# One layout of 40 expert blocks, and both weightings of a unit read in its first step

## The edit

Layer 0's rows have one layout. It has 40 blocks: 32 for the 4,096 rows and one more for each of the 8 experts. The tokens of the first 12 tiles fill whole blocks of it first (at least 17); what is left of each expert after its last full block is put ahead of that expert's rows of the last four tiles, behind `filled` blocks. So blocks from 17 on, and groups from 4 on, wait for the last four tiles. The steps for those tiles are no longer one per block but bunched: one ahead of the loop, then 4, 1, 3, 3 and 2 after blocks 0, 2, 3, 5 and 6; their scatters stand at blocks 11 to 13 rather than 17 to 24, and a group is transposed when the group before it has two blocks left, not at that group's first block.

In the second attention both weightings of a unit (`both_weighted`, into `yb` and a new buffer `yb2`) are taken in the first of its two steps, after which the bank counts as read; the second step splits both. In the first three blocks of that attention the plan's steps go to evenly spaced slots, without those in which diagonal score tiles are corrected.

The core of the diff:

```diff
 TILES = ((0, NT - TC), (NT - TC, NT))
-def most_blocks(tiles):
-    return (2 * P * tiles + E0 * (P - 1)) // P
-BLOCKS = ((0, most_blocks(NT - TC)), (most_blocks(NT - TC), most_blocks(NT - TC) + most_blocks(TC)))
-NBLK = BLOCKS[1][1]
+NBLK = 2 * S // P + E0
+NFULL = -(-(2 * P * (NT - TC) - E0 * (P - 1)) // P)
+NHELD = 2 * (NT - TC) + E0
+BLOCKS = ((0, NFULL), (NFULL, NBLK))
 GB = 4
-GROUPS = [(b, min(b + GB, hi)) for lo, hi in BLOCKS for b in range(lo, hi, GB)]
+GROUPS = [(b, min(b + GB, NBLK)) for b in range(0, NBLK, GB)]
+NEARLY = NFULL // GB
...
-LATE_SPREAD = 17
-FOLD_SHARED = 8
+LATE_SPREAD = ((11, 3), (12, 3), (13, 2))
+FOLD_SHARED = 20
 GATES_AT = 16
-FIRST_COLLECT = BLOCKS[0][1] + RW + 1
-LOADS_AT = {}
-for _q in range(HS, len(GROUPS)):
-    _b = GROUPS[_q - HS][1] - 1
-    LOADS_AT.setdefault(_b if GROUPS[_q][0] < BLOCKS[0][1] else max(_b, LATE_SPREAD + 2 * TC), []).append(_q)
+FIRST_COLLECT = NHELD + RW
+LOADS_AT = {13: (4, 5), 15: (6, 7), 17: (8,), 20: (9,)}
...
         slots = sorted(sorted(range(lo, hi), key=lambda s: (self.busy(s), s))[:len(steps)])
+        if self.L == 1 and b < NG - 1:
+            free = [s for s in range(lo, hi) if self.busy(s) < 2]
+            slots = [free[i * len(free) // len(steps)] for i in range(len(steps))]
...
+        yb2 = sb("yb2", [P, CW])
...
+            over_b = sb("over_b", [P, NBLK - NFULL, 3 * E0], BF16, scope=a0)
+            thr = sb("thr", [P, 3, E0], scope=a0)
+            seg = sb("seg", [P, 4, E0], scope=a0)
+            wixf = sb("wixf", [P, NBLK - NFULL], scope=a0)
...
-        LATE_AT = {b: [step] for b, step in enumerate(late)}
+        LATE_AT, i = {}, 0
+        for b, n in ((-1, 1), (0, 4), (2, 1), (3, 3), (5, 3), (6, 2)):
+            LATE_AT[b], i = late[i:i + n], i + n
...
-                sp.wait_ge(scattered, 16 * 2 * TILES[0 if lo < BLOCKS[0][1] else 1][1])
+                sp.wait_ge(scattered, 16 * 2 * TILES[q >= NEARLY][1])
...
-            for q in range(HX, HS):
+            for q in range(HX, NEARLY):
...
-            late = [(k, a) for k in range(*TILES[1]) for a in range(2)]
+            late, late_n = [(k, a) for k in range(*TILES[1]) for a in range(2)], 0
             first = [(c, i) for c in range(2) for i in range(2 * TC)]
             pool.wait_ge(w_loaded, 16 * 3 * EARLY)
             pool.wait_ge(w_last, 16 * 2)
             pool.wait_ge(attended, 1)
             for b in range(NBLK):
-                if b == BLOCKS[1][0]:
-                    pool.wait_ge(slots_ready, 2)
                 weights_of(b)
-                if LATE_SPREAD <= b < LATE_SPREAD + 2 * TC:
-                    if b == LATE_SPREAD:
-                        pool.wait_ge(slots_ready, 2)
-                    spread_rows(*late[b - LATE_SPREAD])
+                for at, n in LATE_SPREAD:
+                    if b == at:
+                        if late_n == 0:
+                            pool.wait_ge(slots_ready, 2)
+                        for k, a in late[late_n:late_n + n]:
+                            spread_rows(k, a)
+                        late_n += n
                 if b == FOLD_SHARED:
                     fold_shared()
                 if b >= FIRST_COLLECT:
                     if b == FIRST_COLLECT:
                         pool.wait_ge(scattered, 16 * 2 * NT)
-                        stored_until(BLOCKS[0][1])
+                        stored_until(NHELD)
...
+            def late_steps(b):
+                for step in LATE_AT.get(b, ()):
+                    if step[0] == "aoT":
+                        out_turn(0, step, LATE, aoc)
+                    else:
+                        aux(0, step, LATE)
+            pe.wait_ge(attended, 1)
+            late_steps(-1)
             hidden_block(0)
-            pe.wait_ge(attended, 1)
             pe.wait_ge(w_loaded, 16 * (3 * EARLY + 1))
             for b in range(NBLK):
                 q = GROUP_OF[b]
-                if b == GROUPS[q][0] and q + 1 < len(GROUPS):
+                if b == GROUPS[q][1] - 2 and q + 1 < len(GROUPS):
                     turn_rows(q + 1)
                 if b + 1 < NBLK:
                     hidden_block(b + 1)
                 else:
                     hidden0(0)
                 output_block(b)
-                for step in LATE_AT.get(b, ()):
-                    if step[0] == "aoT":
-                        out_turn(0, step, LATE, aoc)
-                    else:
-                        aux(0, step, LATE)
+                late_steps(b)
...
+            def both_weighted(u, c, src, read):
+                weighted(1, u, 0, c, src)
+                weighted(1, u, 1, c, src, yb2).then_inc(read[0], 1)
+                dve.wait_ge(*read)
+            def keys_split(g, c):
                 cols = slice(CW * c, CW * (c + 1))
-                link(weighted(1, 1, 0, c, src))
-                split(keys(0, g)[:, cols], 1).then_inc(k_ready[1], 1)
-                dve.wait_ge(k_ready[1], 2 * (NC * g + c) + 1)
-            def key_version2(g, c, src, read):
-                cols = slice(CW * c, CW * (c + 1))
-                weighted(1, 1, 1, c, src).then_inc(read[0], 1)
-                dve.wait_ge(*read)
-                split(keys(1, g)[:, cols], 1).then_inc(k_ready[1], 1)
-                dve.wait_ge(k_ready[1], 2 * (NC * g + c) + 2)
-            def query_version1(b, src):
-                c = b // NG
-                link(weighted(1, 0, 0, c, src))
-                split(qst[:, b % 2, 0, :], 0).then_inc(q_ready[1], 1)
-                dve.wait_ge(q_ready[1], 2 * b + 1)
-            def query_version2(b, src, read):
-                weighted(1, 0, 1, b // NG, src).then_inc(read[0], 1)
-                dve.wait_ge(*read)
-                split(qst[:, b % 2, 1, :], 0).then_inc(q_ready[1], 1)
-                dve.wait_ge(q_ready[1], 2 * b + 2)
+                for v_, y_ in enumerate((yb, yb2)):
+                    split(keys(v_, g)[:, cols], 1, y_).then_inc(k_ready[1], 1)
+                    dve.wait_ge(k_ready[1], 2 * (NC * g + c) + v_ + 1)
+            def queries_split(b):
+                for v_, y_ in enumerate((yb, yb2)):
+                    split(qst[:, b % 2, v_, :], 0, y_).then_inc(q_ready[1], 1)
+                    dve.wait_ge(q_ready[1], 2 * b + v_ + 1)
...
                     dve.wait_ge(unit1_psum, c + 2 if c else 1)
-                    key_version1(0, c, b)
-                    key_version2(0, c, b, (unit1_read, c + 2 if c else 1))
+                    both_weighted(1, c, b, (unit1_read, c + 2 if c else 1))
+                    keys_split(0, c)
...
-                    query_version1(b, bank(w.bank[step]))
+                    both_weighted(0, b // NG, bank(w.bank[step]), (w.read, w.use[step] + 1))
...
-                    key_version1(g, c, bank(w.bank[step]))
+                    both_weighted(1, c, bank(w.bank[step]), (w.read, w.use[step] + 1))
...
-                    first = ("q",) + step[1:]
-                    query_version2(step[1], bank(w.bank[first]), (w.read, w.use[first] + 1))
+                    queries_split(step[1])
                 elif step[0] == "k2":
-                    first = ("k",) + step[1:]
-                    key_version2(step[1], step[2], bank(w.bank[first]), (w.read, w.use[first] + 1))
+                    keys_split(step[1], step[2])
...
                 if piece == 1:
-                    link(v.tensor_scalar(nb_i[:, 0, :], c_[:, n - 1, :], float(P - 1), None, ALU.add))
+                    if part == 0:
+                        link(v.tensor_scalar(nb_i[:, 0, :], last, 0.0, None, ALU.add))
+                    else:
+                        link(v.tensor_tensor(nb_f[:], last, rest_, ALU.add))
+                        link(v.tensor_scalar(nb_i[:, 0, :], nb_f[:], 0.0, None, ALU.add))
                     link(v.tensor_single_scalar(nb_i[:, 1, :], nb_i[:, 0, :], 7, op=ALU.logical_shift_right))
                     v.tensor_copy(nb_f[:], nb_i[:, 1, :])
                     link(v.tensor_copy(nb_c[:, 0, :], nb_i[:, 1, :]))
-                    running["ends"] = sums((nb_c[:, 0, :], nb_c[:, 1, :]), E0)
-                ends = running.get("ends")
+                    ends = sums((nb_c[:, 0, :], nb_c[:, 1, :]), E0)
+                    if part == 0:
+                        link(v.tensor_copy(thr[:, 0, :], ends))
+                        v.tensor_scalar(thr[:, 1, :], iota_e[:], filled, 1.0, ALU.add, ALU.add)
+                        link(v.tensor_tensor(base, ends, nb_f[:], ALU.subtract))
+                    else:
+                        v.tensor_scalar(thr[:, 2, :], ends, filled, float(E0), ALU.add, ALU.add)
+                        link(v.tensor_tensor(step_, ends, nb_f[:], ALU.subtract))
...
                 if piece == 2:
-                    v.tensor_tensor(over_b[:, 0:nb, :], iota_b[:, 0:nb].unsqueeze(2).to_broadcast([P, nb, E0]),
-                                    ends.unsqueeze(1).to_broadcast([P, nb, E0]), ALU.is_ge)
-                    v.tensor_tensor(p_, p_, tot[:, 0:n, :], ALU.subtract)
```

(100 more changed lines are left out.)

## What the kernel has to compute

```python
# layer 0, mixture of experts: 8 experts of 512 hidden units, two per token
gates = xf @ rW + rb
topk_vals, topk_idx = jax.lax.top_k(gates, TOP_K)
topk_probs = jax.nn.softmax(topk_vals, axis=-1)
onehot = topk_idx[:, :, None] == jnp.arange(NUM_EXPERTS)[None, None, :]
w = jnp.sum(topk_probs[:, :, None] * onehot, axis=1)
h = _gelu(jnp.einsum('td,edh->eth', xf, W1) + b1[:, None, :])
y = jnp.einsum('eth,ehd->etd', h, W2) + b2[:, None, :]
moe = jnp.einsum('te,etd->td', w, y)
# layer 1, attention
scores = jnp.einsum('bhqd,bhkd->bhqk', qh, kh) * scale
idx = jnp.arange(S, dtype=jnp.float32)
decay = jnp.exp(-LAMBDA_DECAY * TIME_STEP * jnp.abs(idx[:, None] - idx[None, :]))
scores = scores * decay[None, None, :, :]
attn = jax.nn.softmax(scores, axis=-1)
out = jnp.einsum('bhqk,bhkd->bhqd', attn, vh)
```

## Where the time went without the edit

| | before |
|---|---|
| median of 3 runs | 1383.02 us (1382.01 to 1383.91) |
| profiled execution, its own time | 1389.49 us |
| its span | 1387.7 us |
| TensorE (PE) busy | 1232.5 us, 89% |
| ScalarE (ACT) busy | 1085.5 us, 78% |
| VectorE (DVE) busy | 603.5 us, 43% |
| GpSimd (POOL) busy | 150.3 us, 11% |
| mean granted TensorE clock | 0.964 |

### Its profile

One profiled execution on the slowest core, in us unless ns is written; L12 is line 12 of the kernel. 1 busy time (PEld: TensorE's weight loads), 2 busy tenths in 40 slices (PEclk: granted clock), 3 DMA queues, 4 the chain that ended last, 5 costly groups with the idle time before them and its releaser, 6 DMA issues.

```text
span 1387.7 us, 21685 instructions
## 1 busy us (share of the span) xinstructions
PE 1232.5 (89%) x8421; PEld 462.0 (33%) x8421; DVE 603.5 (43%) x1516; ACT 1085.5 (78%) x1020; POOL 150.3 (11%) x175
## 2 busy tenths in 40 slices
PE   5699999999999998899988698899999999998895
PEld 4322222223222222898655222222222222222332
DVE  6555534335335443442255566624324234231456
ACT  2399999999999998355422488899999999999462
POOL 2230000000000150455130000000000000000130
PEclk9799999999999999899999799999999999999996
DMA  2111412311211122312010100000000000000001
GB/s 66 49 47 56 145 49 66 115 64 62 62 46 47 56 82 76 88 52 81 22 29 1 36 1 1 1 1 1 1 1 1 1 1 1 1 1 2 1 0 31
DMA packets 62739, 50.15 MB, mean 36 GB/s; under 512 B 14237, under 2 KB 60024, under 8 KB 62632
## 3 DMA queue, kind: packets, MB, share of 16 engines
q1 hardware_dynamic: 60584, 44.50, 10.5%
q0 software_dynamic: 2048, 4.20, 1.0%
HBM read 39.41 MB, written 9.27 MB: 35 GB/s over the span
## 4 chain that ended last, share of the span: by engine, by line
PE 57%; ACT 15%; DVE 14%; issue 13%; DMA 1%; SPq 0%; DVEq 0%; POOL 0%; POOLq 0%; ACTq 0%
PE ps L1481 20%; ACT sb_pr L1081 14%; PE ps L1461 12%; PE ps L1621 3%; PE ps L1612 3%; PE ps L1645 2%; PE ps L1348 2%; PE ps L1631 2%; DVE sb_pr L2185 2%; DVE sb_yb L1898 2%; PE ps L1759 1%; DVE ps L2192 1%; PE ps L1356 1%; DVE sb_hib L1878 1%; DVE sb_qst L1875 1%
## 5 line engine op out<-in xcount | busy, mean ns | idle before, releaser
L1081 ACT ACTIVATE sb_pr<-ps 128x1536 f32<-128x1536 f32 (+1 forms) x684 | 934.7, 1500 | 59.0 <-PE ps L1461 51.4
L1481 PE MATMUL ps<-sb_pr,sb_vh 128*9 128x512 f32 x3072 | 406.7, 602 | 1.6 <-DVE sb_pr L2185 1.3
L1461 PE MATMUL ps<-sb_qst,sb_kst 32*128 32x512 f32 (+3 forms) x1664 | 273.8, 477 | 35.5 <-ACT sb_pr L1081 26.4
L1461 PEld LDWEIGHTS ps<-sb_qst,sb_kst 32*128 32x128 f32 x1664 | 109.1, 184 | 387.3 <-ACT sb_pr L1081 343.4
L2185 DVE TENSOR_TENSOR sb_pr<-sb_pr,sb_tb 128x1024 f32<-128x1024 f32 (+7 forms) x108 | 111.1, 1064 | 75.8 <-ACT sb_pr L1081 74.6
L1481 PE MATMUL ps<-sb_pr,sb_vlo 128*9 128x512 f32 x1024 | 135.0, 599 | 2.7 <-DVE sb_pr L2185 2.5
L1461 PE MATMUL ps<-sb_qst,sb_kB 32*128 32x512 f32 (+3 forms) x576 | 94.1, 459 | 22.8 <-ACT sb_pr L1081 22.0
L2192 DVE TENSOR_TENSOR ps<-ps,sb_dtri 128x384 f32<-128x384 f32 (+2 forms) x128 | 52.0, 430 | 115.5 <-PE ps L1461 115.5
L1137 ACT ACTIVATE sb_hb<-ps,sb_wring 128x128 f32<-128x128 f32 x184 | 52.6, 368 | 60.4 <-PE ps L1612 60.4
L1461 PEld LDWEIGHTS ps<-sb_qst,sb_kB 32*128 32x128 f32 x576 | 38.6, 184 | 159.5 <-ACT sb_pr L1081 143.4
L2198 DVE COPY sb_ot<-ps 128x512 f32<-128x512 f32 x32 | 22.1, 691 | 147.5 <-PE ps L1481 147.5
(11 more groups left out here) (318 smaller groups left out, 1083.8 us busy)
## 6 DMA issues: line engine op xcount, KB each, us to landing
sb_tb<-relrows SPq DMA_DIRECT2D x32, 768.0 KB
sb_wres<-in_L_ffn_W_dram SPq DMA_DIRECT2D x16, 256.0 KB, 6.2
hs<-sb_zrow SPq DMA_DIRECT2D x1, 2944.0 KB, 15.3
ys<-sb_ysb SPq DMA_DIRECT2D x46, 64.0 KB, 1.5
sb_xn<-hs SPq DMA_DIRECT2D x5, 256.0 KB, 3.8
sb_hsb<-hs SPq DMA_DIRECT2D x5, 256.0 KB, 4.0
sb_x<-in_L_attn_x_dram SPq DMA_DIRECT2D x4, 256.0 KB, 4.4
sb_w<-in_L_ffn_sW_dram SPq DMA_DIRECT2D x4, 256.0 KB, 4.9
```

The lines of the kernel that those rows point to most:

```text
L1081: a_.activation(probs(L, lo, hi), ps[:, b:b + hi - lo, :], ACT.Exp).then_inc(exp_done[L], 1)
L1461: last = mm(ps[:, n % (SL * SLOTS), lo:hi], keys(v, g)[part, P * kb:P * (kb + 1)], qst[part, b % 2, v, lo:hi], start=True, stop=True)
L1481: last = mm(ps[32 * h:32 * h + VM, 6 + b % 2, :], v_[:, kb, GH * g + h, 0:VM], probs(L, GH * t + h, GH * t + h + 1)[:, 0, :], start=(kb == ...
```

## Forecast, written ahead of the run

The prediction took TensorE to bound the expert-block loop and ScalarE's exponentials the second attention. Loop 8, attention 7 and the steps before it 0.5 us gave 1383.0 - 8 - 7 - 0.5 = 1367.5 us, range 1358 to 1378 us.

## Timing with the edit

The kernel now needs 0.65% less time.

| | before | after |
|---|---|---|
| median, 4 runs each | 1382.53 us (1382.01 to 1383.91) | 1373.22 us (1372.17 to 1375.87) |
| ratio | | 0.9935, 95% interval 0.992 to 0.9951 |
| profiled execution, its own time | 1389.49 us | 1373.94 us |
| its span | 1387.7 us | 1371.9 us |
| mean granted clock of it | 0.964 | 0.967 |

The kernel became 9.3 us faster.

What follows compares the result with a forecast made beforehand.

Steps and rivals of the forecast that it cites:

- Forty blocks instead of 46 save 13 us.: Expert-block loop, bound by TensorE at 2.22 us a block: six blocks fewer save 13 us on the path.
- Net of the loop: 8 us.: Expert-block loop: of the 13 us saved, 8 us remain after the row-load stall and VectorE's bunched steps.
- The stall at block 16's rows: Loop: group 4's rows load only after block 13 is read, TensorE turns them at block 14; about 3.5 us stall.
- The bunched steps on VectorE: Loop, blocks 0 to 6: the plan's bunched steps delay reads of the output banks; two banks absorb most, 1.5 us cost.
- GpSimd's ring of four weights: Loop: GpSimd's weight copies, 0.62 us and four blocks ahead, absorb the bunched scatters and the later fold.
- The second attention gives back 7 us.: Second attention: reading the bank twice in the first step and spreading steps return 7 us of about 13.5 us excess.
- the stretch of 900 to 950 us: Second attention: counted as third key-making block, ScalarE idling 2.09 us per 50 us as TensorE waits for the unit's bank.
- The steps before that attention gain 0.5 us.: Steps ahead of the second attention: another 0.5 us gained.
- The way to the other side: Late second scatter, groups 4 and 5 stall TensorE over 14 us, key steps gain nothing: 1388 us; slower by over 0.2%: 0.05.

## Looking back

### Why the time lay in the forecast range, and the loop was wrong

The measured 1373.2 us (9.3 us faster) lie inside the range of 1358 to 1378 us, but 5.7 us above the forecast of 1367.5 us. That the miss is no larger is in part luck: the loop was forecast too well by 5 us or more, the attention and the steps ahead of it too modestly by over 3 us.

**The main cause of the gain is the second attention, not the smaller number of expert blocks.** With the change to the second attention alone (both readings of a unit's bank in its first step, and even placement), on 46 blocks, the kernel took 1372.6 us, where the whole change took 1374.3 us and the kernel before 1384.9 us on the same chip. The 40 blocks alone, on another chip, brought 3.5 us (1384.5 us; 1 to 6 us by the interval), and on top of the attention part nothing measurable, though the intervals leave room for some 5 us either way. Not all of the measured gain is the edit's own work: between a trace of before and one with the attention part alone lay 16.6 us, of which 8.4 + 2.5 us are in the second attention and the stage ahead of it, and 4.4 us in the last stage, which no edit touches and which ran at a granted clock of 0.94 against 0.90.

- *"Forty blocks instead of 46 save 13 us."* The size was right for the work alone: with the late tiles' scatters left out, and no load waiting for them, the forty blocks took 93.5 us, against 107.4 us for 46 in the traces of before.
- *"Net of the loop: 8 us."* This step failed. The loop shrank from 107.4 to 104.4 us in the first pair of traces (105.3 us in another trace of after; kernels with 46 blocks lay between 105.9 and 107.4 us). The stall at block 16's rows was forecast at 3.5 us and was 3.7 us. The bunched steps on VectorE were forecast at 1.5 us more and cost 2.3 + 2.1 us where before there were 2.9 us, so 1.5 us more. Two things were missing. GpSimd's ring of four weights was said to absorb the bunched scatters and did not: 1.9 us of waits, and 0.7 us more went to a wait for ScalarE. And TensorE ran longer at the lower of its two clock levels: after the wait for rows eight matmuls took 1.71 us, not 0.89 us. In the whole loop hidden and output matmuls were busy 92.8 us, where at the rate of before they would have been 88.8 us, so 4.0 us, a term that the prediction did not have. Added up: 13.3 us less work (six blocks of 2.22 us), 10.7 - 2.9 = 7.8 us more of waits, 4.0 us of slower matmuls, and 4.8 - 3.2 = 1.6 us less of small recurring waits make 3.1 us less, and the loop was 3.0 us shorter.
- *The cause behind these terms* is one that the prediction saw only as its last link. Rows of all 16 tiles share one layout, so only the first 16 blocks can run before the last four tiles are normalised, gated, planned, scattered and loaded; before, 31 blocks could. Sixteen blocks, each with 2.22 us of matmuls, are 36 us of work. The last scatter was done on GpSimd 42.1 us after the loop's start, and the rows landed 48.7 us after it (557.3 to 606.0 us). The two lengths are not independent, as the steps of that chain run between the blocks on the same engines. Placing the steps one per block only moved the waits (7.6 us for weights, 7.1 us for rows; 1378.0 us against 1374.3 us); leaving out the scatters, and loading block 16's rows ahead of the loop, removed 12.1 us.
- *What held the load of those rows* was, in the chain of waits of after, the store of block 13 ahead of it and not a scatter. With the steps one per block the last scatter landed 2.2 us after its start; if it did so here (598.45 us), the rows were there to be loaded at about 600.7 us, an estimate, 2.4 us before the load began. So up to 2.4 of the 3.7 us may be the place of the load in the program's order, as the prediction had it. No run issued it earlier with the scatters kept, so how the 12.1 us divide is open.
- *"The second attention gives back 7 us."* Right in mechanism, and close in size. From first scores to last outputs it went from 499.2 and 497.6 us to 490.9 us, and to 489.2 us with the attention part alone. Even placement alone brought 5.4 us of that, and reading a unit's bank twice in one step another 3.0 us on top of it. One reading under the forecast was off: the stretch of 900 to 950 us, whose 2.09 us of idle time it counted, lies behind the key units, whose matmuls end at 881 us before; it was 2.16 us after.
- *"The steps before that attention gain 0.5 us."* Too small. With the attention part alone this stage fell from 116.8 to 114.3 us, with the placement alone it stayed at 117.1 us: TensorE's waits for the weightings of units in VectorE's tile `yb` fell from 4.5 + 1.1 us to 3.1 us there. The first pair of traces shows 4.4 us here, and some of that is clock: eight matmuls of the shared experts that took 4.88 us before took 3.43 us after.
- *The way to the other side* (over 14 us of stalls, 1388 us) had the right place but was too dear: the added waits came to 7.8 us, and the diagonal corrections took no more of the attention than before.

TensorE's clock gate is described in the Trainium skill, "TensorE: Matmul & The Clock Gate", Part 1: the array runs at half rate unless activity releases it, and how busy it has been recently decides. The traces agree: after the wait of 3.7 us for rows, the first two groups of eight matmuls took 1.71 us each and the fourth 0.89 us. The page also says that how many matmuls run slow varies from run to run; here spans of the same kernel varied from 1377.5 to 1392.5 us with mean granted clocks of 0.973 and 0.960.

### What to carry to other kernels

Work that runs anyway is also cover: before blocks are merged into one layout, compare the chain that must end before the merged part can start (here its rows landed 48.7 us after the loop's start) with the work that may run ahead of it (16 blocks, 36 us, where it was 31 blocks). A wait of TensorE should be priced with the slow matmuls that may follow it: here 7.8 us of added waits came with 4.0 us of slower matmuls. Where an in-order engine feeds another through one bank, free the bank in the first step, even if that takes a second buffer, and spread the steps: together that alone gave as much as the whole change (1372.6 and 1374.3 us). And a stage that no edit touches tells what the clock adds to a pair of traces: the last stage here took 104.4 us at a granted clock of 0.94 and 108.8 us at 0.90.

### What the runs showed of the hardware

- The same kernel's executions on one chip spread over 15 us (1379.25 to 1394.21 us in 29 runs of before), going with the mean granted clock (0.973 at the shortest, 0.959 and 0.960 at the longest). The kernel of the 40 blocks alone spread over 5 us only (1382.11 to 1387.07 us), at 0.959 to 0.965.
- A wait of TensorE was not always followed by slow matmuls. After the VectorE chain early in the loop, the first eight took 2.07 us in one trace of after and 1.16 us both in the second and in the trace without late scatters; in the second the next eight took 1.70 us, without the scatters 0.89 us.
- An indirect scatter held GpSimd for 0.96 us, with 0.3 us to the next scatter behind it, and the last one landed 2.2 us after its start in the trace with one step per block.
